# A four-layer graph network: the third layer multiplies by its weights first and uses the adjacency blocks as stationary operand for four batches at a time

## The edit

The third layer is rewritten. Each batch of `X` is first transposed on TensorE (`x_tr`) and copied to SBUF by ScalarE (`x_t`). One matmul of 384 moving columns per node tile then applies all three weights (`h_mm`). ScalarE writes the products for the upper and lower triangle to `H` in rounded form (256 columns) and the product for the diagonal, scaled by the diagonal's entries, to SBUF (128 columns). VectorE writes the remainders (`h_low`, 256 columns). GpSimd adds the bias and the diagonal term into `X`. When four batches are in `H`, `agg` multiplies: for each of 8 output tiles, 9 adjacency blocks times 2 parts, each one matmul with a 128 x 128 adjacency block as stationary operand and 512 moving columns (four batches x 128 channels). The output is no longer transposed. VectorE adds it to `X` and takes the statistics (`g_stats`).

The order on TensorE is: weights of batches 0 to 3, `agg` of the first group, weights of batches 4 to 7, `agg` of the second group with the preparation of layer four between its tiles. The norms of layer three are done in place: batches 0 to 3 by ScalarE during the second group, batches 4 to 7 during the first batch of layer four, two by VectorE, one by ScalarE and one by GpSimd. The buffers are laid out anew for this. The layer-two norm before it is shared, half of the tiles by VectorE and half by ScalarE.

```diff
             # TensorE
-            def adj_part(p, banks, diag, ranges, upper):
...
-                                mm = nc.tensor.matmul(banks(c0, c1), x_m, AT[:, m, c0:c1], start=first, stop=True,
-                                                      skip_group_check=True)
...
-                        for j, w in enumerate((1, 2, 0)):
-                            mm = nc.tensor.matmul(ob[t // HT][:, t % HT * P:(t % HT + 1) * P],
-                                                  UDL[:, 1 - p, j, t * P:(t + 1) * P], wl2[:, w, :],
-                                                  start=(j == 0), stop=(j == 2))
...
+            def x_tr(b):
                 for q in range(2):
+                    pe.wait_ge(c_xa if q else c_x, b + 1)
+                    if b:
+                        pe.wait_ge(t_ok, 2 * b - 1 + q)
+                    for t in range(HT):
+                        tr = nc.tensor.transpose(psT[q][:, t * P:(t + 1) * P], X[:, b, q * HT + t, :], ident[:])
+                    tr.then_inc(t_ps, 1)
+
+            def h_mm(b):
+                for t in range(NT):
+                    i = b * NT + t
+                    if t % HT == 0:
+                        pe.wait_ge(t_ok, 2 * b + 1 + t // HT)
+                    if i >= 4:
+                        pe.wait_ge(h_lo, i - 3)
+                    if b == 4 and t == 2:
+                        pe.wait_ge(a_y, NT)
+                    nc.tensor.matmul(h_bank(t)[:, 0:3 * C], slot(b)[:, t * P:(t + 1) * P], wl2f, start=True,
+                                     stop=True).then_inc(h_ps, 1)
+
+            def agg(g, nb):
+                i = g * NT + nb
+                if nb == 0:
+                    pe.wait_ge(h_hi, 32 * (g + 1))
+                    pe.wait_ge(h_lo, 32 * (g + 1))
...
+                if i >= 2:
+                    pe.wait_ge(a_y, i - 1)
+                terms = [(0, m, AT[:, m, nb * P:(nb + 1) * P]) for m in range(nb + 1, NT)]
+                terms += [(0, nb, DU[:, nb, :])]
+                terms += [(1, m, AT[:, m, nb * P:(nb + 1) * P]) for m in range(nb + 1)]
+                for j, (kind, m, a_blk) in enumerate(terms):
+                    for part in range(2):
+                        mm = nc.tensor.matmul(a_bank(i), a_blk, H[:, 2 * part + kind, m, :], start=(j + part == 0),
+                                              stop=(j == len(terms) - 1 and part == 1))
+                mm.then_inc(a_ps, 1)
+
+            c_tr(0)
+            for b in range(4):
+                c_tr(b + 1)
+                x_tr(b)
+                h_mm(b)
+            for nb in range(NT):
+                agg(0, nb)
+                if nb % 2 == 0:
+                    x_tr(4 + nb // 2)
+                    if nb < 6:
+                        c_tr(5 + nb // 2)
+            for b in range(4, B):
+                h_mm(b)
             l3, first = att_pe(pe, 3, A3), Batch(-1, -1, 1, B)
...
+            prep = {3: (0,), 4: (1, 2), 5: (3,), 6: (4, 5), 7: (6, 7)}
+            for nb in range(NT):
+                agg(1, nb)
+                l3(first, prep.get(nb, ()))
+            pe.wait_ge(a_y, 2 * NT)
             batches(pe, B, l3)

             # ScalarE
+            def h_hi_diag(b, ts):
+                for t in ts:
+                    cs = slice(b % 4 * C, b % 4 * C + C)
+                    act.wait_ge(h_ps, b * NT + t + 1)
+                    nc.scalar.copy(H[:, 0:2, t, cs],
+                                   h_bank(t)[:, C:3 * C].rearrange("p (k c) -> p k c", k=2)).then_inc(h_hi, 1)
+                    nc.scalar.activation(slot(b)[:, t * P:(t + 1) * P], h_bank(t)[:, 0:C], ACT.Copy,
+                                         scale=dcol[:, t:t + 1]).then_inc(h_r, 1)
...
+            for b in range(4):
+                x_t(b)
+                h_hi_diag(b, range(0, HT))
+                c_lnexp(b + 1)
+                h_hi_diag(b, range(HT, NT))
+                c_norm(b + 1)
+            for b in range(4, B):
+                x_t(b)
+                if b < B - 1:
+                    c_lnexp(b + 1)
+                    c_norm(b + 1)
+            for b in range(4, B):
+                h_hi_diag(b, range(NT))
+                if b == 4:
+                    g_lnexp(0)
...
             # VectorE
+            def h_low(b, ts):
+                for t in ts:
+                    cs = slice(b % 4 * C, b % 4 * C + C)
+                    dve.wait_ge(h_hi, b * NT + t + 1)
+                    dve.wait_ge(h_r, b * NT + t + 1)
+                    nc.vector.tensor_tensor(H[:, 2:4, t, cs],
+                                            h_bank(t)[:, C:3 * C].rearrange("p (k c) -> p k c", k=2),
+                                            H[:, 0:2, t, cs].bitcast(F32), ALU.subtract).then_inc(h_lo, 1)
+
+            def g_stats(g, nb):
...
+                y = X[:, 4 * g:4 * g + 4, nb, :]
+                nc.vector.tensor_tensor(y, v4(a_bank(i)), y, ALU.add).then_inc(a_y, 1)
...
+                for b in range(4):
+                    nc.vector.bn_stats(statg[:, b * NT + nb, :], X[:, 4 * g + b, nb, :]).then_inc(a_bn, 1)
...
+            for b in range(4):
+                c_stats(b + 1)
+                h_low(b, range(0, HT))
+                c_norm(b + 1)
+                h_low(b, range(HT, NT))
+            for nb in range(NT):
+                g_stats(0, nb)
+                if nb < 6:
+                    (c_norm if nb % 2 else c_stats)(5 + nb // 2)
+            for b in range(4, B):
+                h_low(b, range(NT))
+                if b == 4:
+                    g_refine(0)
+            for nb in range(NT):
+                g_stats(1, nb)
...
+            def l3_and_norm(k):
+                for r in range(NT):
+                    l3(k, (r,))
+                    if k.index == 0 and r == 1:
+                        g_refine(1)
+                    if k.index == 0:
+                        for q in range(2):
+                            last_norm(dve, norm_dve, q, r, e_x4)
```

More of the change, by code:

```diff
@@ L105, in graph_layers @@
         scol = sb("scol", [P, 2, NT, 4])
+        dcol = sb("dcol", [P, NT])
+        mvg = sb("mvg", [P, 4 * NT, 2])
+        newtg = sb("newtg", [P, 4, 4 * NT])
+        rstdg, nbiasg = sb("rstdg", [P, 2, 4 * NT]), sb("nbiasg", [P, 2, 4 * NT])
+        with nc.sbuf_tensor("FR", [P, 2, 2, N], F32R) as FR, nc.sbuf_tensor("arena", [P, 84 * 256], F32) as arena:
+            pass
+        H = sb("H", [P, 4, NT, HN], F32R)
+        sb("H_rest", [P, 36 * 256])
         def region(kb, size_kb):
@@ L115, in graph_layers, with attention_regions @@
         X2 = X[:].rearrange("p b t c -> p (b t c)")
-        xs = region(0, 8).rearrange("p (q t c) -> p q t c", q=2, c=C)
         xtS = region(0, 8).rearrange("p (q n) -> p q n", q=2)
[L119 to L132, removed]
+        def attention_regions(xT_kb, hN_kb, T_kb, U_kb, PT_kb, OT_kb, Y_kb):
+            return (region(xT_kb, 4), region(hN_kb, 8).rearrange("p (q t c) -> p q t c", q=2, c=C),
+                    region(T_kb, 16).rearrange("p (q n) -> p q n", q=4), region(U_kb, 8).rearrange("p (q n) -> p q n", q=2),
+                    region(PT_kb, 32).rearrange("p (q m n) -> p q m n", q=2, m=NT),
+                    region(OT_kb, 4).rearrange("p (q n) -> p q n", q=2),
+                    region(Y_kb, 4).rearrange("p (q t c) -> p q t c", q=2, c=C))
+        REG = {0: attention_regions(8, 12, 20, 36, 44, 76, 80), 3: attention_regions(56, 60, 68, 32, 0, 40, 44)}
+        xs = region(48, 8).rearrange("p (q t c) -> p q t c", q=2, c=C)
+        Z1f = region(0, 84)
+        DU = agHL[:, 0].rearrange("p (t n) -> p t n", t=NT)
+        agS = region(32, 8).rearrange("p (q n) -> p q n", q=2)
         diag_tmp = dinvb[:].rearrange("p (t c) -> p t c", c=C)
-        Yc = region(60, 4).rearrange("p (t c) -> p t c", c=C)
-        xb2 = region(64, 8).rearrange("p (q t c) -> p q t c", q=2, c=C)
+        Yc = [region(80, 4).rearrange("p (t c) -> p t c", c=C), dinvb[:].rearrange("p (t c) -> p t c", c=C)]
+        statg = bnst[:].rearrange("p h a b -> p (h a b)").rearrange("p (t k) -> p t k", k=6)
+        wl2f = wl2[:].rearrange("p k o -> p (k o)")
         blin, b0c, b1c, g1c, be1c, b2c, g2c, be2c, bsum = (
@@ L192, in zrow, with slot, h_bank, a_bank @@
         def zrow(h, b, c0, n):
-            return Z1f[:, bass.ds(b * N + (h * B * N + c0), n)]
+            return Z1f[:, bass.ds(b * N + ((1 - h) * 48 * 256 + c0), n)]
+        def slot(b):
+            return region(48 + 4 * b, 4)
+        def h_bank(t):
+            return psS[t % 4 // 2][:, t % 2 * HN:(t % 2 + 1) * HN]
+        def a_bank(i):
+            return psS[1][:, i % 2 * HN:(i % 2 + 1) * HN]
+        def last_norm(eng, op, q, r, sem_x):
+            for t in {3: (0, 1), 4: (2, 3), 5: (4, 5), 6: (6, 7)}.get(r, ()):
+                i = q * NT + t
+                if t == 0:
+                    eng.wait_ge(a_nw, 2)
+                    alone(eng)
+                n = op(X[:, 4 + q, t, :], rstdg[:, 1, i:i + 1], nbiasg[:, 1, i:i + 1])
+                if t == NT - 1:
```

(186 more changed lines are left out.)

181 lines of the change are left out of this document (27 added, 154 removed).

## What the kernel has to compute

```python
def _L2_gnn_ref(x, W, adj, bias):            # the third layer
    adj_0 = jnp.diag(jnp.diagonal(adj))
    adj_1 = jnp.triu(adj, k=1)
    adj_2 = jnp.tril(adj, k=-1)
    h = jnp.einsum('bjf,kfo->kbjo', x, W)    # three weights, 128 x 128 each
    out = (jnp.einsum('ij,bjo->bio', adj_0, h[0]) + jnp.einsum('ij,bjo->bio', adj_1, h[1])
           + jnp.einsum('ij,bjo->bio', adj_2, h[2]))
    return out + bias[None, None, :]

x = _layernorm(x + _L0_gnn_ref(x, adj, ...))
x = _layernorm(x + _L1_gnn_ref(x, adj, ...))   # ends in a batch norm over all batches
x = _layernorm(x + _L2_gnn_ref(x, W, adj, bias))
x = _layernorm(x + _L3_gnn_ref(x, adj, W, a))  # attention
```

## The kernel as it stood

| What | Value |
| --- | --- |
| median of three runs | 858.38 us |
| the profiled execution's own time, and its span | 858.77 us, 857.0 us |
| PE, DVE, ACT, POOL busy, share of the span | 91%, 73%, 63%, 25% |
| mean granted TensorE clock, share of full speed | 0.967 |
| 520 to 540 us (inside layer three): PE, DVE, ACT, POOL busy of 20 us | 19.06, 14.37, 8.16, 2.38 us; clock 1.00 |
| 430 to 460 us (start of layer three): PE busy of 30 us, clock | 18.17 us, 0.68 |
| 590 to 605 us (end of layer three): PE busy of 15 us, clock | 10.85 us, 0.69 |
| 605 to 625 us (start of layer four): PE, DVE busy of 20 us, clock | 16.33, 17.16 us, 0.72 |

### Its profile

The page is one execution under the profiler, slowest core; times in us unless marked ns, Lnnn a source line. Parts: engine busy times, 40 slices in busy tenths (PEclk is TensorE's granted clock), DMA queues, the critical chain, the costliest instruction groups (busy, mean ns, idle before and its releaser), DMA issues.

```text
span 857.0 us, 13994 instructions
## 1 busy us (share of the span) xinstructions
PE 779.8 (91%) x4010; PEld 570.3 (67%) x4010; DVE 628.1 (73%) x1634; ACT 539.7 (63%) x1071; POOL 216.7 (25%) x346
## 2 busy tenths in 40 slices
PE   5899999999999999997749999998799999999985
PEld 2566666666666668883339988997666665666642
DVE  2677777877779676776866767734888888898883
ACT  6877787686776856658303445443677777777771
POOL 0110000000000000004011111210558667767771
PEclk9999999999999999998959999999699999999998
DMA  8331011020000000000000000000001011101001
GB/s 317 159 123 50 2 50 49 0 73 0 0 0 1 0 1 0 0 1 0 0 1 1 26 24 0 0 1 25 0 2 50 14 37 49 30 31 37 25 13 37
DMA packets 22964, 26.32 MB, mean 31 GB/s; under 512 B 1168, under 2 KB 18832, under 8 KB 22928
## 3 DMA queue, kind: packets, MB, share of 16 engines
q1 hardware_dynamic: 22928, 25.90, 8.9%
HBM read 17.50 MB, written 4.19 MB: 25 GB/s over the span
## 4 chain that ended last, share of the span: by engine, by line
PE 34%; DVE 15%; issue 7%; POOL 4%; ACT 2%; DMA 2%; SPq 0%; DVEq 0%; POOLq 0%; ACTq 0%
PE psS L803 7%; PE psS L847 5%; PE psO L288 4%; PE psS L832 3%; PE psT L269 3%; DVE arena L528 3%; PE psO L890 2%; PE psB L890 2%; DVE arena L534 2%; DMA arena<-X 2%; DVE arena L559 2%; PE psS L853 1%; DVE stats L1098 1%; POOL arena L775 1%; DVE stats L565 1%
## 5 line engine op out<-in xcount | busy, mean ns | idle before, releaser
L288 PE MATMUL psO<-arena 128*128 128x512 f32 x512 | 240.2, 595 | 0.8 <-ACT arena L458 0.8
L447 ACT COPY arena<-psT 128x512 f32<-128x512 f32 x256 | 138.2, 592 | 92.1 <-PE psT L269 92.1
L269 PE MATMUL psT<-ident,arena 128*128 128x128 f32 x1024 | 138.1, 279 | 19.2 <-ACT arena L417 18.6
L417 ACT ACTIVATE arena<-arena,negmax 128x1024 f32<-128x1024 f32 x128 | 148.8, 1162 | 9.4 <-POOL negmax L764 8.8
L269 PEld LDWEIGHTS psT<-ident,arena 128*128 128x128 f32 x1024 | 118.8, 143 | 44.5 <-ACT arena L417 19.7
L288 PEld LDWEIGHTS psO<-arena 128*128 128x128 f32 x512 | 88.7, 191 | 68.7 <-issue 68.6
L534 DVE SCALAR_TENSOR_TENSOR arena<-arena,scol 128x1024 f32<-128x1024 f32 x64 | 90.9, 1420 | 12.8 <-POOL arena L767 12.7
L514 DVE SCALAR_TENSOR_TENSOR arena<-psS,G 128x1024 f32<-128x1024 f32 x64 | 77.8, 1216 | 21.5 <-PE psS L236 20.7
L767 POOL TENSOR_SCALAR arena<-arena,scol 128x1024 f32<-128x1024 f32 x64 | 78.5, 1230 | 48.1 <-DVE small L528 48.1
L520 DVE CUSTOM_DVE_ANT_0 arena<-psS,arena 128x1024 f32<-128x1024 f32 x64 | 78.3, 1224 | 11.2 <-DVE arena L514 8.7
L528 DVE CUSTOM_DVE_ANT_0 arena<-psS,G 128x1024 f32<-128x1024 f32 x64 | 77.6, 1214 | 3.3 <-issue 2.4
(11 more groups left out here) (149 smaller groups left out, 1230.9 us busy)
## 6 DMA issues: line engine op xcount, KB each, us to landing
arena<-xt_dram SPq DMA_DIRECT2D x8, 512.0 KB, 3.6
X<-adj_dram SPq DMA_DIRECT2D x4, 1024.0 KB, 10.4
X<-adjt_dram SPq DMA_DIRECT2D x4, 1024.0 KB, 12.0
X<-x_dram SPq DMA_DIRECT2D x8, 512.0 KB, 4.1
arena<-X SPq DMA_DIRECT2D x8, 512.0 KB, 3.0
out_dram<-arena SPq DMA_DIRECT2D x16, 256.0 KB, 2.3
wl2S<-wl_dram SPq DMA_DIRECT2D x1, 192.0 KB, 8.7
w<-w_dram SPq DMA_DIRECT2D x2, 64.0 KB, 7.6
```

What stands on the lines that cost most here:

```text
L269: tr = nc.tensor.transpose(psT[half][:, m * P:(m + 1) * P], T[:, tile % 4, blk * P:(blk + 1) * P], ident[:])
L288: mm = nc.tensor.matmul(psO[:], hN[:, q, m, :], PT[:, hq, m, :], start=(m == 0), stop=(m == NT - 1))
L417: nc.scalar.activation(T[:, r % 4, :], T[:, r % 4, :], ACT.Exp, bias=negmax[:, i:i + 1], scale=-1.0 if L == 3 else 1.0, accum_out=sums[:, ...
L447: nc.scalar.copy(PT[:, hq, half * HT:(half + 1) * HT, j * P:(j + 1) * P], v4(psT[half][:])).then_inc(A["pt_done"], 1)
```

## Timing with the edit

The edit saved 2.2% of the run time.

The changed kernel took 839.32 us (median of four runs, 838.32 to 840.92), the kernel before 858.74 us. The ratio is 0.9776, with a 95% interval of 0.9761 to 0.9792: 19.4 us faster. Forecast were 849 us, 9 us faster, in a range of 838 to 862 us.

What follows compares the result with a forecast made beforehand. TensorE was taken to set layer three's pace before the change, ScalarE the new weight phases. Layer three's 10, 44, 43, 24, 40 and 2 us made 163 against 172.1, 9 us less: 849 us, range 838 to 862.

Steps and rivals of the forecast that it cites:

- the shorter end: End of layer three: only 2 us for the last statistics remain in the sum, the last four batches' norms having moved.
- Both halves: Layer four's first batch: moved norms cost VectorE some 5 us, which a TensorE already at full clock about pays back.
- the step of the prediction that failed: Weight phases: they stop TensorE and hang on ScalarE, some 0.7 us per tile, about 11 us a batch for batches 0 to 3.
- its forecast (24 us: Second weight phase, 32 tiles of batches 4 to 7: ScalarE's some 0.7 us per tile makes 24 us, with nothing beside it.
- The strongest case for slower: Weight phases: TensorE, half idle, runs at the low clock; kernel about 869 us; slower overall had chance 0.20.
- The 20 us that the prediction set on this case: Weight phases: added cost if, at the low clock, matmul, copy and remainder wait for each other.
- The term that was mis-sized: First weight phase, batches 0 to 3: ScalarE with norm, logarithm and transposes' copies, about 11 us a batch, 44 us for four.
- the sum for layer three: Layer three as stretches of one path: 10, 44, 43, 24, 40 and 2 us, 163 us against 172.1.
- 40 forecast with a slow start of the clock: Second aggregation group: 40 us, with layer four's preparation and a slow start of the clock.
- 43 forecast: First aggregation group: 43 us, with its transposes and VectorE's statistics beside it.

## Looking back

### Why the direction and the range were right, and the size was half

**The main cause.** The kernel gained because the adjacency products take TensorE less time: 11.3 us a batch before, 66.4/8 = 8.3 us after, 24 us in all. Some 14 us of that are the 16 matmuls of the diagonal (1.8 us a batch), which left TensorE. The rest comes from putting 512 columns at 0.23 us in the place of matmuls of 128 columns at 0.11 us: the other products of a batch had 24 of those, and four of them cost 0.44 us, so the estimate from these prices is 24 x 8 x (0.11 - 0.23/4), some 10 us. When each 512-column matmul was split into four of 128, with the same blocks and the same columns, the kernel took 958.6 us instead of 839.3; a part of that loss is the low clock of the second group, but at a granted clock of 1.00 in the first the small ones followed each other every 0.108 us, 0.43 for four. When one block more was added to each output tile, 32 matmuls worth 7.4 us, it took 846.2: the groups run at TensorE's pace, the second fully, the first in part.

**The second cause is the end of layer three.** Between the last adjacency product and layer four's first row lay 15.1 us of copies, weights, statistics and norms; now 2.3. With the last four batches' norms put back ahead of layer four, on the same engines, the kernel took 847.4 us, 8.1 more; the end of layer three itself grew by 7.1 us in the trace, so their move is worth 7 to 8 of the 19.4 us. The prediction had the shorter end in its sum, and let what layer four pays for it cancel out: 5 us more for VectorE in layer four's first batch, paid back by a TensorE already at full clock. Both halves failed, and layer four took 3.5 us more. The norms cost it nothing that the runs show (260.3 us with them in it, 260.5 without; its first 20 us ran mostly at the low clock in both), and TensorE did not keep its clock: it stood idle 3.9 us ahead of layer four's first transposes, and the clock read 0.50 to 0.57 from 580 to 600 us. TensorE's timelines show what that cost, in the kernel before and then in the changed one, for the same 16 small matmuls:

```profile
614.30 1.85 PE L350 MATMUL psB<-wa,arena 128*128 128x4 f32 x16
```

```profile
591.00 3.41 PE L383 MATMUL psB<-wa,arena 128*128 128x4 f32 x16
```

From the first row to the 8 weight matmuls that follow the batch's first two value products the changed kernel took 604.17 - 575.98 = 28.2 us, the kernel before 625.72 - 600.22 = 25.5. That is most of the 3.5 us that layer four lost.

**The gain was partly given back in the weight phases, as forecast, but not for the reason given.** This is the step of the prediction that failed: it said that TensorE is half idle there and that ScalarE sets the pace, with 0.7 us a tile and, for batches 0 to 3, about 11 us a batch. It put no price on TensorE's own weight matmuls, although the kernel before had one: 24 f32 matmuls of 128 columns in 5.4 us, or 0.68 us for 384 columns. In the second phase ScalarE needs 0.645 us a tile and TensorE 0.657, since the 384-column f32 matmul runs as two instructions of 0.33 us. With ScalarE's diagonal copies left out the kernel took 838.2 us, with TensorE's share of the diagonal left out 838.5, against 839.3. With both left out the second phase, with its start-up, shrank from 24.5 to 18.8 us. That the phase came out near its forecast (24 us, measured 21.8) is in part luck: two engines happen to be at one pace, and 24 us stand for 0.75 us a tile (0.35 + 0.40, the scaled copy measured 0.27).

The first phase, batches 0 to 3, goes by these runs at VectorE's pace, which the prediction did not count there: a batch takes 8.3 us from one set of layer-two norms to the next, with ScalarE relieved (35.3 us for the phase) as with TensorE relieved (35.3), and 8.3 to 8.8 in the changed kernel (35.9).

Weights first saved TensorE nothing on the weights themselves: 24 matmuls of 128 columns took 5.4 us a batch before, 8 x 0.657 = 5.3 us after.

**The strongest case for slower did not come about.** It was TensorE losing its clock in the weight phases. TensorE was busy 7.9 to 9.1 us of 10 inside them, not half idle, and the granted clock read 1.00 from 440 to 570 us. That it was busier than forecast is not shown to be the reason: with its matmul cut to 256 columns it was busy only 7.3 and 6.6 us of 10 from 450 to 470 us, and the clock read 1.00 there too. It read 0.84 when ScalarE's copy was gone as well and TensorE stood still for 2.4 to 2.6 us behind VectorE's norms in each of the first three batches. The 20 us that the prediction set on this case were not put to a test.

**The term that was mis-sized.** Of the 12.5 us by which the sum for layer three was too high (163 forecast, 150.5 measured), 8 are the first weight phase: forecast 11 us a batch, 44 in all, measured 35.9. The 11 us were more than ScalarE had to do: 8 tiles at 0.645 us, two copies at 0.58, four norms at 0.39 and 0.4 for logarithm and exponential make some 8.3 us a batch, an estimate from the changed kernel's rows, and VectorE's batches were as long. The second weight phase and the second group (40 forecast with a slow start of the clock, 36.7 measured without one) make up most of the rest; the first group was nearly right (43 forecast, 44.4 measured).

The range held narrowly: 839.3 us lies 1.3 us inside its fast end.

What stays open: how much of the 12.8 us at the end is due to the new order of weights and adjacency, beyond the 7 to 8 us of the norms, was not tried by itself. Nor was a first weight phase with VectorE relieved.

### What to carry to other kernels

Price a matmul by the time at which the next one follows in the trace, per column and type, and count how many instructions one call becomes: that told here what 512 columns are worth, and would have told that the f32 weights keep TensorE busy. Before you blame one engine for a phase, put the others' time per tile beside it; when two stand at the same pace, relieving one shows nothing, and the engine that paces one phase need not pace the next. Look at what lies between the last product of a stage and the first of the next: norms that the next stage needs only later fit into slack there, here for 7 to 8 us.

### What the runs showed of the hardware that was not expected

- TensorE can be busy without a gap and stay at the low clock. With 128-column matmuls in F32R back to back the granted clock was 0.50 for some 105 us, while the same matmuls in the first group had gone at 1.00. The clock fell between these two windows of that kernel, in which TensorE, after a weight phase and a wait of 1.3 us, went over to the 128-column matmuls:

```profile
565.00:570.00 5.00, 3.93 (x13) 2.00 (x11) 3.26 (x8) 4.97 (x17) 2.21 (x2) 1.00 0.00 0
570.00:575.00 5.00, 4.76 (x29) 4.79 (x30) 0.14 (x1) 5.00 (x14) 2.05 (x1) 0.68 0.23 90
```

It doubled the cost of that group (0.108 to 0.21 us a matmul), and with it the forecast loss of 62 us became 119. The changed kernel went over to its 512-column matmuls at the same place after the same wait, and its clock read 1.00 from there to 570 us, so the wait alone did not do it; why the clock fell stays open. The first of those matmuls, with TensorE's wait before it:

```profile
536.98 0.47 PE L943 MATMUL psS<-H,AT 128*128 128x512 f32 x1 [1.31 <-ACT H L1042]
```

- A plain f32 matmul costs TensorE 0.657/384 = 1.71 ns a column, an F32R one 0.23/512 = 0.45, a ratio of 3.8. The Trainium skill, page "FP8 and Floating Point Precision", section "TensorE Precision Notes", puts a true FP32 matmul at four passes through the array. The trace fits that, if an F32R column is taken as one pass: it measured 3.8.
- Taking work off two engines can make a phase slower by timing alone: with the diagonal left out on TensorE and ScalarE the 2.35 us addition of GpSimd came to lie on VectorE's norms and held them up in each of four batches, 8 us in all, and the kernel took 843.6 us where it took 838.2 and 838.5 with one of the two engines relieved.
